# Router scores of two mixtures computed with the router columns as the stationary operand

### Which function is being tuned?

```python
# stage 4, the first mixture
logits = x @ gate_w.T                      # [2048, 256] @ [256, 8]
mult, sel = _route(logits)                 # two maxima of each token, masked softmaxes
# ... experts of 512 hidden channels, summed with mult

# stage 6, the second mixture
logits = flat @ router_w.T                 # [2048, 256] @ [256, 8]
weights = jax.nn.softmax(logits, axis=-1)
top_w, top_idx = jax.lax.top_k(weights, TOPK)
# ... experts of 176 hidden channels and one shared expert
```

### What was edited?

The operands of the router matmuls change places. The 8 router columns of a chunk are the stationary operand (128 x 8), and the 512 tokens of a group of xT move past them, two matmuls for a group. The scores come out as 8 rows of 512 tokens in a PSUM bank, ScalarE copies the rows to SBUF, and TensorE turns them back with four transposes of 8 x 128 for a group, into the place where the routing read them before. The scores of group g-1 still come behind the transposes of group g, and the rows of group g-2 are turned back behind them. The rows of a group are copied by ScalarE after it has copied xT of the group two further on.

```diff
@@ -274,26 +274,50 @@
                     transpose_group(pe, st, i, p, lambda p, b, c: xn[:, p, b * C + c * P:b * C + (c + 1) * P],
                                     bank, ident[:, :])
 
-        def routed_tensor(pe, st, router, out):
+        rt_scores, rt_rows = sem("rt_scores"), sem("rt_rows")
+        RT_AT = {4: 0, 6: NG}
+
+        def routed_tensor(pe, st, router, out, turned):
 
             prime(pe, tr_ready)
-            for g in range(NG + 1):
-                if g < NG:
-                    transpose_group(pe, st, g // 2, g % 2, lambda p, b, c: xn[:, p, b * C + c * P:b * C + (c + 1) * P],
-                                    bank, ident[:, :])
+
+            def scores(g):
+                pe.wait_ge(xT_ready, XT_AT[st] + (g + 1) * CK + 1)
+                if g >= 2:
+                    pe.wait_ge(rt_rows, RT_AT[st] + g - 1)
+                for c in range(CK):
+                    last = nc.tensor.matmul(turned[g % 2][0:E1, :],
+                                            routers[:, (router * CK + c) * E1:(router * CK + c + 1) * E1],
+                                            xT[:, c * B * S + g * GT:c * B * S + (g + 1) * GT], start=c == 0,
+                                            stop=c == CK - 1)
+                last.then_inc(rt_scores, 1)
+
+            def rows_back(g):
+                pe.wait_ge(rt_rows, RT_AT[st] + g + 1)
+                for b in range(GB):
+                    t = g * GB + b
+                    last = nc.tensor.transpose(out[:, t * E1:(t + 1) * E1], lgT[st][g % 2][0:E1, b * S:(b + 1) * S],
+                                               ident[0:E1, 0:E1])
+                return last
+
+            for g in range(NG):
+                transpose_group(pe, st, g // 2, g % 2, lambda p, b, c: xn[:, p, b * C + c * P:b * C + (c + 1) * P],
+                                bank, ident[:, :])
                 if g == 1:
                     pe.wait_ge(load["rt"], RT_LOADED[st])
                 if g:
-                    pe.wait_ge(xT_ready, XT_AT[st] + g * CK + 1)
-                    for t in range((g - 1) * GB, g * GB):
-                        for c in range(CK):
-                            last = nc.tensor.matmul(out[:, t * E1:(t + 1) * E1],
-                                                    xT[:, c * B * S + t * S:c * B * S + (t + 1) * S],
-                                                    routers[:, (router * CK + c) * E1:(router * CK + c + 1) * E1],
-                                                    start=c == 0, stop=c == CK - 1)
-            return last
-
-        def norm_scalar(act, st):
+                    scores(g - 1)
+                if g >= 2:
+                    rows_back(g - 2)
+            scores(NG - 1)
+            rows_back(NG - 2)
+            return rows_back(NG - 1)
+
+        def routed_rows(act, st, g, turned):
+            act.wait_ge(rt_scores, RT_AT[st] + g + 1)
+            nc.scalar.activation(lgT[st][g % 2][0:E1, :], turned[g % 2][0:E1, :], ACT.Copy).then_inc(rt_rows, 1)
+
+        def norm_scalar(act, st, turned=None):
 
             prime(act, xT_ready)
             for i in range(0, NG // 2):
@@ -302,6 +326,11 @@
                     for c in range(CK):
                         nc.scalar.activation(xT[:, ds(c * B * S + (i * 2 + p) * GT, GT)], bank[2 * p + c][:, :],
                                              ACT.Copy).then_inc(xT_ready, 1)
+                    if turned and i * 2 + p >= 2:
+                        routed_rows(act, st, i * 2 + p - 2, turned)
+            if turned:
+                for g in range(NG - 2, NG):
+                    routed_rows(act, st, g, turned)
 
 
         w1 = carver(work, NWORK)
@@ -817,6 +846,7 @@
         m1_stg = [sem("m1_stg0"), sem("m1_stg1")]
         m1_whi, m1_wlo = sem("m1_whi"), sem("m1_wlo")
         m4_scored = sem("m4_scored")
+        lgT = {4: [m4_a[n] for n in range(2)]}
         m4_routed = sem("m4_routed")
         m4_exp = sem("m4_exp")
         m4_hi, m4_lo = sem("m4_hi"), sem("m4_lo")
@@ -1060,6 +1090,10 @@
                 for c in range(CK):
                     nc.scalar.activation(m4_xT[:, c * B * S + g * GT:c * B * S + (g + 1) * GT], bank[2 * p + c][:, :],
                                          ACT.Copy).then_inc(xT_ready, 1)
+                if g >= 2:
+                    routed_rows(act, 4, g - 2, bank[6:8])
+            for g in range(NG - 2, NG):
+                routed_rows(act, 4, g, bank[6:8])
             for n in range(2):
                 act.wait_ge(m4_routed, n + 1)
                 if n:
@@ -1091,7 +1125,7 @@
                     a2_keys_high(act, j // 2 - 2)
 
         def m1_tensor(pe):
-            routed_tensor(pe, 4, 0, bank[4]).then_inc(m4_scored, 1)
+            routed_tensor(pe, 4, 0, bank[4], bank[6:8]).then_inc(m4_scored, 1)
             pe.wait_ge(m4_routed, 3)
             nc.tensor.matmul(bank[5][:, 0:P], tri[:, :], m4_mask, start=True, stop=True)
             nc.tensor.matmul(bank[5][:, P:2 * P], onesb[:, :], m4_mask, start=True, stop=True).then_inc(m4_scored, 1)
@@ -1601,6 +1635,7 @@
         s6r = [c6(B) for _ in range(3)]
         MS = MI2 + 2
         m2_scored = sem("m2_scored")
+        lgT[6] = m2_a
         m2_routed = sem("m2_routed")
         m2_gated = sem("m2_gated")
         m2_xbr = sem("m2_xbr")
@@ -1701,7 +1736,7 @@
             dve.wait_ge(x_done[6], NG * 2 + 1)
 
         def m2_scalar(act):
-            norm_scalar(act, 6)
+            norm_scalar(act, 6, (bank[4], bank[7]))
             act.wait_ge(m2_routed, 1)
             nc.scalar.activation(r6[3], r6[0], ACT.Exp, scale=-1.0).then_inc(m2_gated, 1)
             for h in range(2):
@@ -1717,7 +1752,7 @@
 
         def m2_tensor(pe):
             prime(pe, m2_down)
-            routed_tensor(pe, 6, 1, bank[6]).then_inc(m2_scored, 1)
+            routed_tensor(pe, 6, 1, bank[6], (bank[4], bank[7])).then_inc(m2_scored, 1)
             pe.wait_ge(m2_routed, 2)
             for t in range(B):
                 last = nc.tensor.transpose(bank[4 + t // 8][0:E2, (t % 8) * 64:(t % 8 + 1) * 64].bitcast(BF16),
```

### Where does the old version spend its time?

One profiled execution on the slowest core, in us unless ns is written; L12 is line 12 of the kernel. 1 busy time (PEld: TensorE's weight loads), 2 busy tenths in 40 slices (PEclk: granted clock), 3 DMA queues, 4 the chain that ended last, 5 costly groups with the idle time before them and its releaser, 6 DMA issues.

```text
span 1451.8 us, 20376 instructions
## 1 busy us (share of the span) xinstructions
PE 956.2 (66%) x7044; PEld 651.4 (45%) x7044; DVE 992.5 (68%) x1969; ACT 500.5 (34%) x945; POOL 655.1 (45%) x671
## 2 busy tenths in 40 slices
PE   1301365887603999950266666689977798896798
PEld 1100134665502666630133334624444698785355
DVE  6999887999522666638688885555556797796532
ACT  2310342000201444440266667122213464564421
POOL 3841533876353333337467777300002453453643
PEclk9555678999556999985555555589998898897799
DMA  9230020110022344445411110200000000000000
GB/s 360 86 101 0 30 58 0 51 48 4 1 76 95 107 144 145 145 148 159 101 36 32 33 35 12 107 0 1 1 0 0 1 2 1 1 1 1 1 30 30
DMA packets 53683, 79.29 MB, mean 55 GB/s; under 512 B 6096, under 2 KB 40144, under 8 KB 53072
## 3 DMA queue, kind: packets, MB, share of 16 engines
q1 hardware_dynamic: 44464, 62.32, 13.5%
q0 software_dynamic: 3504, 10.56, 2.5%
q10 hardware_dynamic: 5616, 5.11, 1.0%
HBM read 56.08 MB, written 24.05 MB: 55 GB/s over the span
## 4 chain that ended last, share of the span: by engine, by line
PE 39%; DVE 37%; POOL 9%; issue 7%; DMA 3%; ACT 3%; SPq 1%; DVEq 0%; ACTq 0%; POOLq 0%
PE bank L1119 7%; DVE work L1375 5%; PE bank L2347 4%; PE bank L1141 3%; PE bank L1736 3%; POOL work L679 2%; POOL expert_rows L1034 2%; DVE work L1951 2%; PE bank L250 2%; PE bank L1745 2%; DVE work L421 2%; DVE stats L209 2%; PE bank L290 2%; DVE work L558 2%; DVE work L560 2%
## 5 line engine op out<-in xcount | busy, mean ns | idle before, releaser
L1039 POOL TENSOR_TENSOR wq<-stg,wq 128x512 bf16<-128x512 f32 x39 | 60.1, 1541 | 128.5 <-ACT wq L1087 128.5
L1119 PE MATMUL bank<-work,stg 128*128 x468 | 108.6, 382 | 0.7 <-issue 0.7
L1375 DVE TENSOR_REDUCE work<-bank 128x2 f32<-128x512 f32 x128 | 82.0, 682 | 39.4 <-PE bank L1507 39.4
L1312 POOL TENSOR_TENSOR xn<-work,xn 128x512 bf16<-128x512 f32 x64 | 80.2, 1275 | 38.7 <-ACT xn L1494 38.7
L1485 ACT ACTIVATE work<-bank 128x512 f32<-128x512 f32 x128 | 69.3, 594 | 79.5 <-PE bank L1528 79.4
L237 POOL TENSOR_TENSOR rstd<-veps,nhalf 128x4 f32<-128x4 f32 x32 | 33.2, 1080 | 133.9 <-DVE veps L228 123.5
L974 DVE COPY stg<-bank 128x512 bf16<-128x512 bf16 x39 | 16.6, 425 | 107.6 <-PE bank L1105 107.6
L1869 POOL TENSOR_TENSOR work<-work,a_c 128x512 f32<-128x512 f32 x64 | 65.8, 1042 | 45.4 <-DVE a_c L1954 45.1
L679 POOL TENSOR_TENSOR work<-ctxT 128x256 f32<-128x256 f32 x128 | 74.8, 612 | 25.3 <-PE bank L770 25.1
L1507 PE MATMUL bank<-work 48*128 48x256 bf16 x256 | 39.0, 403 | 63.8 <-DMA work<-query_halves 33.7
L250 PE MATMUL bank<-ident,xn 128*128 128x128 f32 x160 | 35.4, 405 | 67.9 <-DVE xn L240 67.9
(11 more groups left out here) (325 smaller groups left out, 2757.3 us busy)
## 6 DMA issues: line engine op xcount, KB each, us to landing
stg<-in_experts SPq DMA_DIRECT2D x24, 512.0 KB, 3.6
xT<-in_keys SPq DMA_DIRECT2D x16, 512.0 KB, 4.1
expert_rows<-work SPq DMA_DIRECT2D x1, 4992.0 KB, 32.0
xT<-expert_rows SPq DMA_DIRECT2D x39, 128.0 KB, 2.0
expert_outs<-xn ACTq DMA_DIRECT2D x39, 128.0 KB, 1.8
key_halves<-xT SPq DMA_DIRECT2D x16, 256.0 KB, 4.3
work<-key_halves SPq DMA_DIRECT2D x16, 256.0 KB, 5.4
query_halves<-work SPq DMA_DIRECT2D x48, 64.0 KB
```

The source lines that it names most:

```text
L1039: nc.gpsimd.tensor_tensor(h[:, I1:2 * I1], m4_a[j % 2], h[:, 0:I1], ALU.subtract).then_inc(m4_lo, 1)
L1119: last = nc.tensor.matmul(bank[1 + 2 * (j % 2) + u][:, :], m4_xg[j % 3][:, (a * CK + c) * P:(a * CK + c + 1) * P], w[:, o:o + I1], start=c ...
L1312: nc.gpsimd.tensor_tensor(p[:, 2 * C:4 * C], a2_p[n % 4], p[:, 0:2 * C], ALU.subtract).then_inc(a2_lo, 1)
L1375: nc.vector.tensor_reduce(a2_nmax[b % 2][:, 2 * h:2 * h + 2], bank[n % 2][:, :].rearrange("p (q l) -> p q l", q=2), AX.X, ALU.max, negate= ...
```

### How fast was the old version?

| | |
|---|---|
| time, median of 3 runs | 1451.61 us (1447.92 to 1454.25) |
| time of the profiled execution | 1453.68 us |
| its span | 1451.8 us |
| TensorE busy | 956.2 us (66%) |
| VectorE busy | 992.5 us (68%) |
| ScalarE busy | 500.5 us (34%) |
| GpSimd busy | 655.1 us (45%) |
| mean granted TensorE clock | 0.771 of full speed |
| chain that ended last | PE 39%, DVE 37%, POOL 9%, issue 7% |

### What was predicted before the run?

The prediction took TensorE, busy nearly throughout both router stretches at clock 0.50, as the bound. Savings of 1.6 us in stage 4 and 2.9 us in stage 6, 4.5 us in all, gave 1447 us, range 1440 to 1453.

### Did it help?

Change in run time: -0.69%.

The changed kernel takes 1441.59 us, the median of 5 runs (1438.79 to 1442.62). The kernel before, run five times beside it, has a median of 1451.61 us (1447.92 to 1454.25). The ratio to the kernel before is 0.9931, with a 95% interval of 0.9908 to 0.9954, so 10.0 us or 0.7% of the time are gone. Profiled, it took 1438.79 us with a span of 1437.0 us, and the mean granted clock was 0.785 where it was 0.771.

The account below looks back on a forecast made before the run.

Parts of the forecast that it names:

- Place: Both router stretches: TensorE nearly always busy, score matmuls on the chain of waits in full, about 13.1 us a stage.
- The split: Saving forecast for each router stretch: 1.6 us in stage 4 and 2.9 us in stage 6, 4.5 us in all.
- The terms written down for stage 6: Stage 6 router: TensorE saves 2.6 us, ScalarE's copy exposes roughly 0.7 us, small transposes at half their bound give back 1.6 us.
- Direction and number: Whole kernel: 1447 us; chances 0.28 for faster by over 0.5%, 0.65 for within 0.5%, 0.07 for slower by over 0.5%.
- The price of a 512-column float32 matmul: New router scores: 0.45 us each at clock 0.94, put at 0.88 us at 0.50; a group 1.76 us instead of 3.21.
- The clock inside the stretch: Both router stretches: granted clock 0.50; if longer streams raise it, transposes and scores get cheaper and the gain could reach 10 us.
- its bound of 0.8 us: Turning the rows back: four small transposes a group at the old pitch of 0.2 us, at most 0.8 us a group.
- The tail behind the last scores: End of each router stretch: ScalarE's copy, about 0.55 us a bank, precedes the last four transposes; roughly 0.7 us exposed a stage.
- The stalls on ScalarE in every group: Both router stretches: turns back wait for ScalarE, some 1.2 us exposed in each of eight groups, ending near 1456 us.
- the normalised tokens of the third group: Stage 4 router: the next group's normalised tokens are barely ready in time, which eats some more of the saving; no size given.

### Why the prediction held, and where its sum was wrong

**The main cause.** The kernel became 10.0 us faster (1451.61 to 1441.59 us), and the two router stretches became 8.2 us shorter: from the first transpose to the routing 20.5 to 16.3 us in stage 4 and 21.3 to 17.4 us in stage 6. They did because TensorE's granted clock rises from 0.50 to 1.0, from 1.2 to 2.4 GHz, inside both. The new order saves no work at a given clock. At 0.50 the old scores of a group cost 3.21 us, and the new ones 3.47 us with another 0.59 us for turning them back. At 1.0 it is 1.88 us against 1.81 and 0.34 us. But the scores and the transposes behind the rise run in about half their time (eight transposes: 1.97 us, then 1.02 us). In stage 6 the chain of waits lost 4.1 us of scores (13.06 to 8.92) and 1.6 us of transposes and gained 1.1 us of turns back and 0.6 us of ScalarE's copy, 4.0 us in all against 3.9 between the ends. The clock's part is shown by the old router with one unused 512-column matmul added to each group: more work, the clock rises, and the stretches shrink to 17.5 and 18.6 us. The whole of that kernel shows no gain beyond the noise (ratio 0.9991, interval 0.9974 to 1.0008), as the stages behind stage 4 took its lead back in the trace, so the proof is one of the stretches. The reverse was shown in stage 6: with the new order but streams of 128 columns the clock stayed at 0.50, and the transposes went back to 1.97 us.

**Place: right.** The prediction had the router scores on the chain of waits in both stages and TensorE nearly always busy there, and said that what is saved passes through to the routing. With the change in stage 4 alone the kernel took 1445.49 us, and in stage 6 alone 1446.13 us, 5.8 and 4.8 us under before by their ratios, which together are near the 10 us of both. The split was off: 1.6 us were forecast for stage 4 and 2.9 for stage 6, and the stretches gave 4.3 and 3.9. The terms written down for stage 6 add up to 3.5 us, and nothing says where the other 0.6 went.

**Direction and number: in the range, but by luck.** The time lies inside the forecast 1440 to 1453 us, near its lower end, and on the side that was given a chance of 0.28, a gain of over 0.5%. The forecast of a gain came from a price that was half the real one, at a clock that did not stay. With the measured prices at the clock that the sum assumed, it would have come out slower than before.

**The price of a 512-column float32 matmul: wrong by two.** The prediction read a row of 16 such records in 7.13 us as 16 matmuls of 0.45 us. They are eight: each float32 matmul leaves two records, so one costs 0.88 us at 1.0 and 1.74 us at 0.50 (3.47 us for the two of a group), where the sum had 0.88 us at 0.50. The old scores were misread in the same way, 0.2 us being one record and a matmul with its load 0.4 us, but they went into the sum with their measured total, so the slip hit only what was added. The Trainium skill, "FP8 and Floating Point Precision", section TensorE Precision Notes, says that true float32 takes four passes through the array; the measured 0.88 us for 512 columns is 2,112 cycles of 2.4 GHz, 4.1 a column, and agrees. The same slip made the extra matmuls that were run ahead of the stretches in two experiments twice as long as meant, 14.92 us in stage 4, and spoiled their times.

**The clock inside the stretch: wrong in the likeliest case.** The sum left it at 0.50 and gave the rise one sentence as an upside, with a gain of up to 10 us. It rose, or stayed high, in every trace of the new router with 512-column streams. The two errors met: at 1.0 the scores of a group cost 1.81 us, almost the 1.76 us that had been written down for 0.50. What the sum lacked was the rest that the clock gives, 0.8 to 0.9 us for eight transposes, twice in each stage, and a turn back of 0.34 us instead of its bound of 0.8 us. Hence 8.2 us in the stretches, and 10.0 us in all, where 4.5 were forecast. Had the clock stayed at 0.50, the new order would have cost 0.85 us more a group (3.47 and 0.59 against 3.21 us), 6.8 us over eight groups: an estimate of 1458 us before any overlap, slower than before.

**The tail behind the last scores: right.** About 0.7 us a stage was expected to be exposed by ScalarE's copy of the last rows; it is 0.60 and 0.59 us in the chain of waits.

**The stalls on ScalarE in every group, the way to a slower kernel: did not come.** The copies of the rows were ready in time, and between the scores of one group and the turn back of another TensorE did not wait for ScalarE except at the last, 0.34 us. In stage 4 it waited 0.8 us for the normalised tokens of the third group, as the prediction had feared.

**What stays open.** The stretches account for 8.2 of the 10.0 us. The rest lies within what moves between executions. The loop of the stage 6 experts took 142.0 us at a mean clock of 0.93 in the kernel before, 136.4 us at 0.98 in the changed kernel, and again 142.0 us at 0.94 with the change in stage 6 alone. Two more traces with the new order in both stages, one with extra matmuls ahead of the stretches and one with streams of 128 columns, had 137.2 us at 0.98 and 138.6 us at 0.96, and the old router with the extra matmuls had 139.0 us at 0.96. Whether the new order makes the short loop likelier was not settled. The first 16 us of the attention between the mixtures were 1.8 us shorter in the changed kernel, and as much with the change in stage 4 alone; why is open.

### What carries over to other kernels?

Price a TensorE stage at the clock that it will have, and ask what the change does to that clock. Here one order of a small matmul left the engine recorded as busy for 20.5 of 21 us at 1.2 GHz, and in another order, which costs no less at either clock, it came to 2.4 GHz and its neighbours ran faster. Before taking a duration from a row, count its records against the instructions in the source: a float32 matmul stood in these traces twice, a float32 transpose once. And an experiment that adds work is a clean test of a clock: if a stretch with more work in it is shorter, it was not the work that made the difference. Read it from the stretch, as later stages can take the gain back: here 5.7 us of the two stretches became 1.3 us of the kernel, within the noise.

### What did the runs show of the hardware?

- A stretch recorded as busy stayed at the low clock. In the old router stretches TensorE was busy for 20.5 of 21 us with float32 loads of 128 x 128 and eight moving columns, at 0.50 throughout. Where extra matmuls had brought the clock to 1.0 before the stretch, the old scores of stage 4 started at 382.06 us and the clock was at 0.50 from 384 us on. The Trainium skill, "TensorE: Matmul & The Clock Gate", section What's actually happening, says that a hardware block sets the clock by how busy the engine has been recently. The traces agree on the fall after idle time (in the kernel before TensorE was idle for 3.2 us up to 363.6 us, and the clock fell from 1.0 before 361 us to 0.50 from 365 us on), but here an engine recorded as busy stayed at the low clock, and the measurement decides.
- The load of the stationary operand follows the clock as well: the 16 records of a group's old scores, whose time is mostly loads, took 3.21 us at 0.50 and 1.88 us at 1.0.
- A load of eight columns is short. The record of a 128 x 128 float32 load of the old scores was 333 ns at 0.50 and 186 to 192 ns at 1.0; that of a 128 x 8 load of the new ones 88 to 137 ns and 85 to 90 ns.
